# Moving the masks and the scores among the other matmuls of a software-pipelined attention kernel

## What was changed

`scores` is split in two: `masks(e, h)` has the waits for the bank and the mask matmul, `scores(e, h)` the waits for the kept queries and keys and the small matmuls. For half 0, in rounds 0 to 15, both now stand behind `keys(n, 0)` and directly ahead of `values(n-2, 1)`; in the written-out rounds behind them, `masks` stands directly ahead of `scores` as before. For half 1, `masks` stands ahead of `values(n-1, 0)` and `scores` behind it, in all rounds but the last, where the two calls stay together. The order of the other engines is unchanged.

```diff
-            def scores(e, h):
-
-                if full(e):
-                    need(pe, "a_QT%d" % (0 if packed(e) else h), e)
+            def masks(e, h):
+
+                if full(e):
                     need(pe, "a_KT%d" % h, e)
                     if h == 0:
                         need(pe, "a_gel0", e - 2)
...
                         need(pe, "a_sqq0", e)
                     if h == 1:
                         need(pe, "a_pT0", e)
-                    Q3 = half_of(QT, e, h).rearrange("p (a m) -> p a m", a=PR // 2)
-                    K3 = kept(tile(e), h)
                     b = blocks(e)
                     o = 2 * NK * tile(e) + NK * b[0]
                     n = NK * len(b)
                     mm(sc[h][:, 0:PR // 2 * n].rearrange("p (a k) -> p a k", a=PR // 2), identh[:, :],
                        maskh[:, o:o + n][:, None, :].broadcast_to([P, PR // 2, n]), start=True, stop=False)
+
+            def scores(e, h):
+
+                if full(e):
+                    need(pe, "a_QT%d" % (0 if packed(e) else h), e)
+                    need(pe, "a_KT%d" % h, e)
+                    Q3 = half_of(QT, e, h).rearrange("p (a m) -> p a m", a=PR // 2)
+                    K3 = kept(tile(e), h)
+                    b = blocks(e)
+                    n = NK * len(b)
                     for p in range(PR // 2):
...
             for n in range(0, 16):
                 probs_by_key(n - 2, 1)
-                scores(n - 1, 0)
                 if n == 1:
                     others_by_channel()
                 if n:
                     keys(n, 0)
+                masks(n - 1, 0)
+                scores(n - 1, 0)
                 values(n - 2, 1)
                 if n:
                     queries(n, 1)
...
                 ffn_tokens(n - 2)
+                masks(n - 1, 1)
                 values(n - 1, 0)
                 scores(n - 1, 1)
                 normed_by_channel(n - 2)
...
             probs_by_key(14, 1)
+            masks(15, 0)
             scores(15, 0)
             keys(16, 0)
             values(14, 1)
...
             keys(16, 1)
             ffn_tokens(14)
+            masks(15, 1)
             values(15, 0)
             scores(15, 1)
             normed_by_channel(14)
...
```

More of the change, by code:

```diff
@@ L914, in _ @@
             probs_by_key(15, 1)
+            masks(16, 0)
             scores(16, 0)
@@ L925, in _ @@
             ffn_tokens(15)
+            masks(16, 1)
             values(16, 0)
@@ L938, in _ @@
             probs_by_key(16, 1)
+            masks(17, 0)
             scores(17, 0)
@@ L949, in _ @@
             probs_by_key(17, 0)
+            masks(17, 1)
             values(17, 0)
@@ L962, in _ @@
             probs_by_key(17, 1)
+            masks(18, 0)
             scores(18, 0)
@@ L973, in _ @@
             ffn_tokens(17)
+            masks(18, 1)
             values(18, 0)
@@ L985, in _ @@
             probs_by_key(18, 1)
+            masks(19, 0)
             scores(19, 0)
@@ L993, in _ @@
             ffn_tokens(18)
+            masks(19, 1)
             scores(19, 1)
```

## The program it belongs to

```python
def local_attention(q, k, v):            # 16 heads of 64 channels, window of 32 tokens
    bq = q.reshape(b, h, nw, w, d)
    ...
    bk2, bv2 = (look(bk), look(bv))      # each window sees itself and the one before it
    ...
    mask = (it < jb) | (it > jb + w) | (jb == -1)
    sim = jnp.einsum('bhwie,bhwje->bhwij', bq, bk2) * QK_SCALE
    sim = jnp.where(mask, -jnp.finfo(sim.dtype).max, sim)
    attn = jax.nn.softmax(sim, -1)
    out = jnp.einsum('bhwij,bhwje->bhwie', attn, bv2)
...
for i in range(DEPTH):                   # DEPTH = 6, dim 128
    x = attn_layer(shift_tokens(x), Wqkv[i], q_scale[i], k_scale[i], Wo[i]) + x
    x = ffn_layer(shift_tokens(x), ln_g[i], ln_b[i], W1[i], b1[i], W2[i], b2[i]) + x
```

## Where the time went without the edit

| | |
|---|---|
| median of 3 executions | 476.47 us (476.21 to 477.89) |
| span of the profiled execution | 476.6 us, slowest of 8 cores (469.6 to 476.6 us) |
| PE, matmul | 437.2 us busy, 92% |
| VectorE | 363.0 us busy, 76% |
| ScalarE | 313.7 us busy, 66% |
| GpSimd | 218.6 us busy, 46% |
| mask matmuls, L698 | 38 |
| score matmuls, L705 | 2176, 39.2 us busy |

### Profiler output for the unedited kernel

How to read it: one execution, slowest core, us unless ns; L and a number is a source line. 1 busy time by engine, 2 the same in 40 slices (tenths; PEclk the granted TensorE clock), 3 DMA queues, 4 the chain that set the end, 5 groups by cost and what they waited for, 6 DMA issues and landing times.

```text
span 476.6 us, 13030 instructions; the slowest of 8 cores (469.6 to 476.6 us)
## 1 busy us (share of the span) xinstructions
PE 437.2 (92%) x4682; PEld 319.7 (67%) x4682; DVE 363.0 (76%) x947; ACT 313.7 (66%) x582; POOL 218.6 (46%) x217
## 2 busy tenths in 40 slices
PE   3897999979789999798999999999999999999877
PEld 3364656945368677566767767868877776777766
DVE  5824566678669897786988989888987898789734
ACT  1434767645447786664778778768677777876764
POOL 0000001005266764576486586557657657565700
PEclk9997999999789999998999999999999999999999
DMA  6896520000000020010200022002200100000000
GB/s 172 250 277 196 185 98 1 0 2 0 0 3 14 14 78 2 0 49 13 89 1 2 3 56 90 3 2 52 95 3 3 45 2 3 2 2 2 3 2 17
DMA packets 22011, 21.84 MB, mean 46 GB/s; under 512 B 7230, under 2 KB 19132, under 8 KB 21052
## 3 DMA queue, kind: packets, MB, share of 16 engines
q1 hardware_dynamic: 21516, 20.55, 14.5%
q10 hardware_dynamic: 432, 0.46, 0.4%
HBM read 20.80 MB, written 0.20 MB: 44 GB/s over the span
## 4 chain that ended last, share of the span: by engine, by line
PE 51%; issue 15%; DVE 11%; POOL 9%; SPq 5%; DMA 5%; ACT 3%; DVEq 0%; POOLq 0%; ACTq 0%
PE ps L600 10%; PE ps L442 8%; PE ps L532 6%; PE ps L763 6%; PE ps L705 4%; PE ps L741 4%; POOL arena L1935 3%; DMA arena<-const_own_mask 3%; PE ps L791 3%; PE ps L518 2%; POOL arena L1948 2%; PE ps L820 2%; SPq L381 2%; POOL arena L1956 2%; PE ps L557 2%
## 5 line engine op out<-in xcount | busy, mean ns | idle before, releaser
L442 PE MATMUL ps<-ident,arena 128*128 128x128 f32 x479 | 78.7, 287 | 19.2 <-DVE arena L1677 5.1
L442 PEld LDWEIGHTS ps<-ident,arena 128*128 128x128 f32 x479 | 56.2, 145 | 40.5 <-issue 8.3
L600 PE MATMUL ps<-wqk,xa 128*128 128x512 f32 (+1 forms) x156 | 78.9, 634 | 1.4 <-ACT xa L1101 1.2
L763 PE MATMUL ps<-arena,wvo 128*128 128x128 f32 (+1 forms) x608 | 74.6, 276 | 1.1 <-ACT arena L1175 1.1
L763 PEld LDWEIGHTS ps<-arena,wvo 128*128 128x128 f32 x608 | 70.9, 192 | 2.6 <-ACT arena L1175 2.2
L1948 POOL TENSOR_TENSOR arena<-arena,small 128x512 f32<-128x512 f32 x34 | 35.6, 1046 | 76.0 <-DVE small L1603 76.0
L1941 POOL TENSOR_TENSOR arena<-arena 128x512 f32<-128x512 f32 x40 | 50.8, 1270 | 35.5 <-DVE arena L1571 35.5
L1965 POOL TENSOR_TENSOR arena<-arena,small 128x512 f32<-128x512 f32 (+1 forms) x38 | 36.3, 956 | 37.0 <-DVE small L1645 36.4
L1935 POOL TENSOR_TENSOR arena<-arena 128x512 f32<-128x512 f32 x34 | 43.2, 1270 | 5.5 <-DVE arena L1561 5.0
L1956 POOL TENSOR_TENSOR arena<-arena,small 128x512 f32<-128x512 f32 x40 | 41.8, 1046 | 6.1 <-DVE small L1603 5.1
L1167 ACT ACTIVATE arena<-ps 128x512 f32<-128x512 f32 (+1 forms) x38 | 21.0, 552 | 31.8 <-PE ps L442 31.8
(11 more groups left out here) (143 smaller groups left out, 866.4 us busy)
## 6 DMA issues: line engine op xcount, KB each, us to landing
wqk<-in_L_ffn_Wqkv SPq DMA_DIRECT2D x6, 1024.0 KB, 5.2
w1b<-in_L_ffn_W SPq DMA_DIRECT2D x6, 341.0 KB, 4.0
arena<-const_own_mask SPq DMA_DIRECT2D x1, 1216.0 KB, 13.7
arena<-in_L_attn_x SPq DMA_DIRECT2D x4, 256.0 KB, 7.6
KT<-values_by_channel SPq DMA_DIRECT2D x2, 512.0 KB, 9.3
KT<-in_L_ffn_Wo SPq DMA_DIRECT2D x2, 512.0 KB, 10.9
arena<-values_by_channel SPq DMA_DIRECT2D x2, 512.0 KB, 11.7
arena<-in_L_ffn_Wo SPq DMA_DIRECT2D x2, 512.0 KB, 11.7
```

The lines of the kernel that those rows point to most:

```text
L442: return nc.tensor.transpose(o, i, ident[0:n, 0:n])
L600: return mm(o, tokens_in(e, 0)[:, c:], wqk[:, w:w + 512], start=True, stop=True)
L763: last = mm(op[:, c:].rearrange("p (w q) -> p w q", q=W), wvo[:, o:o + P], of_head(j), start=(h == FIRST_OUT and j == 0), stop=(h != FIRST ...
```

## A guess before measuring

It took PE, nearly without a gap, and VectorE, with little slack, to hand the time to each other in rounds of some 17.7 us: 476.5 + 2 + 0.8 + 0.5 - 0.8 = 479.0 us, range 473.0 to 481.5.

## Timing with the edit

New time over old: 1.0266, so slower.

The changed kernel takes 490.51 us (median of 5; 487.85 at the lowest) against 477.73 us for the kernel before beside it: ratio 1.0266, 95% interval 1.0229 to 1.0303. It is 12.8 us slower. One of the five executions (510.55 us) was slow, with four cores at granted clocks of 0.91 to 0.94, and the ratio is taken without it. The profiled execution spans 486.2 us (481.6 to 486.2 us over the cores; before 469.6 to 476.6).

A forecast was written before the change was run, and what follows sets the result against it.

The forecast's parts named there:

- The maxima start 0.9 us later: Half 0 of each round: two key matmuls, 0.91 us, now ahead of the scores, delay VectorE's first maxima by 0.9 us.
- VectorE absorbs the 0.50 us and some more; 0.2 us a round are left over: VectorE's waits ahead of the attention residual and for key squares absorb most of the delay; some 0.2 us pass on.
- About ten rounds, +2 us: The left-over 0.2 us passes through residual, norms and GpSimd into the next round, over about ten rounds: +2 us.
- Round 1 costs 0.8 us: Round 1, where keys wait for tokens: maxima and subtraction now fall behind that wait, about +0.8 us.
- Round 6 adds 0.5 us: Round 6 has no residual to absorb the delay in, so it may add 0.5 us.
- PE saves 0.15 us for each change between weight shapes, which counts only where PE sets the pace: One fewer 128-row/64-row weight change per half, 0.3 us a round; counts only in the last rounds, -0.8 us.
- The rival of the prediction, 472 us: VectorE absorbs the later scores, PE sets the pace, 16 rounds save 0.3 us each; faster by over 0.5%: chance 0.27.

## Afterwards

### Why the prediction was right on the direction and wrong on the size

**The cause.** The changed kernel is 12.8 us slower (ratio 1.0266) because the first-half scores were put behind matmuls that wait for something the scores don't need. From tile 8 on, the first-half keys of a round read tokens that VectorE writes last in the round before. In the old order the scores and their mask ran on PE while VectorE wrote that residual; in the new order the loop is residual, keys, mask, scores, maxima, all in series. The profile after has VectorE idle 2.49 us in each steady round ahead of the maxima of the first half (0.30 to 0.56 us before), and the round 18.61 us long instead of 17.74. With the new order kept and only this wait gone (the first-half keys of these tiles made from a constant matrix), the nine rounds from tile 6 to tile 15 took 154.8 us, where the changed kernel needs 163.9 and the kernel before 154.6; in the old order the same constant keys changed nothing (ratio 1.0002). On the cores whose granted clock stayed up in this stretch the figures are 154.3 and 163.1 us. So 8.8 of the 12.8 us are this one wait. Up to 0.8 us more in the medians is a fall of the granted clock to 0.50, for some 3.3 us on four of the eight cores, whose cause stays open; most of the rest is lost at the start.

**The direction: right.** The forecast was 479.0 us and slower as the likeliest outcome; it was slower, at 490.5 us.

**"The maxima start 0.9 us later": the step that failed.** The prediction took the keys for 0.91 us of matmul time and never asked what they wait for. The maxima started 2.49 us behind the end of VectorE's round, where they had started 0.30 us (in the round of the edge token) or 0.55 us (in the two behind it) after that end; so they moved by 1.9 to 2.2 us and not by 0.9. With the new order but first-half keys made from a constant, which wait for nothing, the idle time was 1.17 and 1.42 us: that is the 0.9 us of the forecast, and the rest is the wait. The waits list of the kernel before couldn't show it, since there the keys stood behind 1.3 us of mask and scores and the residual was nearly always done by the time they were reached: one wait of 0.2 us was listed. It could be read from the code (`keys` calls `arrived`, which needs the residual of the source tile) and from the timeline of the kernel before, in which the residual (240.91 to 241.86) ended just ahead of the keys (242.03).

**"VectorE absorbs the 0.50 us and some more; 0.2 us a round are left over": right in its kind, mis-sized by the step before.** Where the keys had nothing recent to wait for, the 0.9 us of keys ahead of the scores were absorbed nearly whole: the two rounds between the scores of tiles 1 and 3 grew by 0.11 and 0.04 us, and with keys made from a constant the steady rounds even fell to 17.52 us. Where they waited, VectorE's slack was used up, and in three of the eight rounds concerned the round grew by 0.86 to 0.88 us. In the other five it grew by 1.36 to 1.51 us. They are the rounds in which the residual has a further operation (the one for the edge token; PE then waited 1.06, 1.21 and 0.73 us, and 0.81 us in a steady round), or in which the next tile is a half one, whose queries stand right behind the values and wait for the subtraction of the maxima (0.67 us); how much each adds was not taken apart. "About ten rounds, +2 us" became eight rounds and, with the 1.2 us that the round behind them gives back, +8.5 us, or +9.3 us in the median with the fall of the clock.

**"Round 1 costs 0.8 us": too small.** The scores of tile 0 did fall behind the wait for the first tokens, VectorE was idle 5.09 us ahead of the maxima, and the stretch from the end of the global attention to the maxima of tile 1 went from 21.7 to 24.15 us. With the move in rounds 1 to 7 only, it was 24.14 us and the kernel's ratio 1.0059, so this start is real and has little to do with the later rounds. The forecast put maxima and subtraction (0.8 us) behind the wait and left out the mask and the scores, which now stand behind the keys too: on the slowest cores the key norms began 4.2 us after the keys (123.20 to 127.36) instead of 2.7 us (123.59 to 126.33). The clock is a small part. The first keys took 2.07 us on seven of the eight cores, where the same matmuls take 1.02 us later in the same trace, but the granted clock also fell on seven of eight cores of the kernel before. Cores on which it was low for some 7 us of this stretch can be set side by side: they took 21.9 to 22.0 us in the four traced kernels with the old order in round 1, and 23.9 to 24.2 us in the four with the new one. So 1.9 us or more of the 2.4 are the order.

**"Round 6 adds 0.5 us": right in sign.** The stretch from tile 3 to tile 6 grew by 0.85 us in the median, rounds 5 to 7 together. The granted clock fell in it on all eight cores of the kernel before and on six of the changed kernel. On cores where it didn't, the stretch took 48.16 us with the new order and 46.7 us where only rounds 8 to 15 were moved, so the order cost 1.4 us there.

**"PE saves 0.15 us for each change between weight shapes, which counts only where PE sets the pace": half right.** With the second half's part of the change alone the steady rounds shrank by 0.10 us (17.65 from 17.75). In the last rounds, where the prediction booked 0.8 us, nothing came: tile 15 to the end took 97.6 us before and after. That part alone gave a ratio of 0.998 with an interval that holds 1. The Trainium skill, in "TensorEngine Tiling (Array Packing)", section "Key Properties", says that a change of the tiling mode drains TensorE. The trace agrees in sign: with the old order the two keys matmuls took 1.06 us until the 64-row values behind them began, and in front of the 128-row mask, where nothing blocked them (the run with the constant keys), they took 0.86.

**The rival of the prediction, 472 us, didn't come.** Its condition was that VectorE absorbs the later scores and PE sets the pace. The first half of it held where the keys were made from a constant and didn't wait (17.52 us a round, or 0.2 us gained), but the real keys wait, and that took the gain away many times over.

The Trainium skill, in "PSUM — Partial Sum Buffer", section "Engine vs sequencer instructions", says that TensorE's matmuls start and complete in program order. By that, a mask or a score behind a blocked key cannot start, whether or not its own operands are there. The trace agrees: the keys of round 8 started at 241.81, 0.05 us after the residual ended, and mask and scores followed at 242.78 and 243.08, though the kept queries and keys they read (ScalarE's copies in the same window) had been ready since 240.3.

### What to carry to other kernels

When a group of matmuls is moved behind another in an engine's order, it takes over every wait of that other group: list what each `need` of the new predecessor waits for, and look for the one that is written last on the engine which the moved group feeds. A wait that the waits list shows as nothing may be covered by exactly the work that the change moves away; look for the time by which its releaser ended ahead of it (here 0.17 us in the round of the edge tile). If such a reordering is wanted for fewer changes of weight shape, keep only the part that exposes no wait. Here that is the part of the second half, worth 0.1 us a round, against 0.87 us or more for one exposed wait. The part of the first half paid in no round with real keys: moved in rounds 1 to 7 only, where the source is older, the kernel was still 0.6% slower, most of it lost in round 1, whose keys wait for the first tokens.

### What the runs showed of the hardware that was not expected

With the scores of tile 0 behind the first keys, the granted clock fell more often at the start of the layers. In the changed kernel PE waits 2.56 us in one piece ahead of the first tokens, then 1.23 us more, and the first keys run at the lower level:

```profile
121.53 0.44 PE L442 MATMUL ps<-ident,arena 128*128 128x128 f32 x2 [2.56 <-DVE arena L1452]
123.20 2.08 PE L600 MATMUL ps<-wqk,xa 128*128 128x512 f32 x2 [1.23 <-ACT xa L1120]
125.06 0.42 PE L695 MATMUL ps<-maskh,identh 128*128 128x256 bf16 x1
125.42 1.08 PE L712 MATMUL ps<-KT,both 64*32 64x64 f32 x32
126.42 2.22 PE L600 MATMUL ps<-wqk,xa 128*128 128x512 f32 x4
```

The keys (L600, two matmuls) take 2.08 us here, 1.08 us at 130.30 us and 1.02 us at 146.06 us with the same shape: the two levels of 1.2 and 2.4 GHz. The granted clock from 118 to 124 us was 0.52 to 0.65 on six of the eight cores; on this core it fell later. The four behind them (2.22 us) are at the higher level again for the greater part. The kernel before, with mask and scores of tile 0 between its waits, had six such matmuls in 2.84 us on one core and in 4.46 to 5.49 us on the seven others, so it was not free of it either. Over all traces: in the four with the old order in round 1, 10 of 32 cores kept the full clock from the end of the global attention to the maxima of tile 1, and the stretch took 20.6 us on them; in the four with the new order none of 32 did. That the order brings the fall about is not shown by this, as no run changed PE's idle time there by itself.
